# A memory-attention and FP4 feed-forward kernel on eight cores: its last stretch put in another order

## The chip, the cores and the metric

The kernel runs on the 8 cores of one Trainium2 chip. Each core has TensorE (PE: matmuls and transposes, results in the eight PSUM banks), VectorE (DVE), ScalarE (ACT), GpSimd (POOL) and SyncE (SP, which only issues transfers here). Each works through its own queue in order; semaphores tie them together. The metric is the device time in microseconds (us) of the slowest core.

## The reference, cut to what matters

A sequence of 4 x 1024 rows of 256 goes through a layer with a test-time memory (8 heads of 128, chunks of 64 rows), then through a feed-forward net with block-wise 4-bit quantisation. Both have a residual and a layer norm behind them:

```
x = _layernorm(x + attn(x))
x = _layernorm(x + ffn(x))

vals = silu(q @ w0) @ w1                       # retrieval, w0 and w1 per chunk and head
vals = rmsnorm(vals) * (mh_gamma + 1) * gate
out  = vals @ w_combine

gate = fp4(x) @ fp4(w_gate).T ; up = fp4(x) @ fp4(w_up).T      # 704 columns each
h    = silu(gate) * up
out  = fp4(h) @ fp4(w_down).T
# fp4: blocks of 16, scale = max|x| / 6, nearest of 0, .5, 1, 1.5, 2, 3, 4, 6 with sign
_layernorm(x) = (x - mean) / sqrt(var + 1e-5)
```

## The kernel before

Two cores share a sequence; each owns 512 output rows, four tiles of 128 rows (tile 0 to tile 3, `OWN = 4`). A long first part (until about 238 us) runs the memory: a loop over steps, two head groups (of four heads) to a tile. Retrieval trails it by one step, so when the loop ends the retrieval of the very last step (`RLAST`, tile 3's second head group) is still to be done, and with it tile 3's residual, norm and quantisation. The work that the change touches starts there.

**Retrieval of the last step**, a chain over four engines: `retrieve_x` (PE, L1377, in two pairs of heads), Silu into `ax` (ACT, L602), `retrieve_vals` (PE, L1389), squares into `vsq` (ACT, L606), their sum `vss` (DVE, L894), two small operations on POOL (power -1/2 into `vrs`, L402; times the gate into `vsc`, L404), the scaled values (DVE, L898), `retrieve_vT` (four transposes on PE, L1400), their eviction from PSUM into `vT_high` (ACT, L611), the remainder `vT_low` (DVE, L903), `combine` (PE, L1404), `residual` (DVE, L912). Behind it `ffn_tokens(3)` norms and quantises tile 3's rows; `turn(("end", 3))` transposes them (PE, L1357, evicted by ACT, L578) for tile 3's products.

**Feed-forward of a tile j**, its 704 hidden columns in two halves s (0: 384 columns, 1: 320). `hidden_half(j, s, part)` on PE (L1430) makes the gate product (part 0) or the up product (part 1). `silu_gate` and `ups_out` on ACT (L714, L721) bring them out of PSUM. `hidden(j, s)` on DVE (L1162) multiplies them and quantises the result in eight steps: product (L1177), block maxima (L939), inverse (L942), reciprocal (L948), scaling (L951), two additions that round (L955, L958) and the step back to values (L963). Between the scaling and the first of the additions stands a square on ACT (`square_hidden`, L597). `down_transposes(j, s)` on PE (L1595) turns the quantised halves, `h_transposed` on ACT (L728, lines L734 and L737) evicts them into `raw_up`, and `down(j, s)` on PE (L1605) multiplies by `wd`. `down(j, 0)` begins with an opening matmul that adds the residual `x1` into the bank through the identity (L1609); the product's matmuls are L1613.

**The final norm of a tile**, `result(j)` on DVE (L1185), is `layer_norm` (L914) in four steps: statistics from PSUM (L920), their aggregate (L923), variance plus epsilon (L926), then, after POOL has taken the power -1/2 (L413), the normalising step (L929) straight from PSUM into `x1`. SP then stores the tile (L359).

All orders in this stretch are written out by hand. DVE's is a list of `go(work, n)` (the next n steps of a piece of work) and `by_turns(a, b, steps=n)` (n times a step of each); `h31` is `hidden(3, 1)`, and so on.

Of the kernel before, what the change touches and what calls it, by code (L numbers as in the profile page):

```python
# [7 lines left out]
ALU = mybir.AluOpType  # L8
ACT = mybir.ActivationFunctionType
# [6 lines left out]
B, S, D = 4, 1024, 256  # L16
# [7 lines left out]
OWN = T // PARTS  # L24
# [21 lines left out]
def titans_attention_then_fp4_ffn(nc, window, own, store_g, retrieve_g, w_kv, w_q, w_step, w_mom, w_decay, w_gate,  # L46
                                  w_combine, mh_gamma, mem_w0, mem_w1, ff_gate, ff_up, ff_down, out):
    ctx = ExitStack()
    with ctx:
# [3 lines left out]
        def sem(name):  # L53
            return ctx.enter_context(nc.semaphore(name))
# [134 lines left out]
        bst, ymv, yve, yrs = ([sb(f"{name}_{j}", cols) for j in range(2)] for name, cols in (("bst", 6), ("ymv", 2), ("yve", 1), ("yrs", 1)))  # L189

        bank = [ctx.enter_context(nc.psum_tensor(f"bank{j}", [P, 512], F32)) for j in range(8)]
        b_h1, b_pred, b_T, b_mix, b_x, b_vals = (bank[j] for j in range(6))
# [45 lines left out]
        fw_q, turn_pe, turn_act = sem("fw_q"), sem("turn_pe"), sem("turn_act")  # L238
        f_x, f_xq, f_down, f_bn, f_out = (sem("f_" + n) for n in ("x", "xq", "down", "bn", "out"))

# [76 lines left out]
        def _(sp):  # L317
# [39 lines left out]
            for t in range(OWN):  # L357
                sp.wait_ge(f_out, t + 1)
                sp.dma_start(out[t * P:(t + 1) * P, :], x1_v[:, t, :]).then_inc(stored, 16)  # L359
# [3 lines left out]
        def _(pool):  # L363
# [101 lines left out]
            block_scale(3, 1)  # L465
            while norms[0] < 2 * OWN:
                layer_norm_scale()

        @block.scalar
        def _(act):  # L470
# [250 lines left out]
            def ups_out(j, s):  # L721
# [4 lines left out]
                nc.scalar.activation(ups[j % 2][s][:, 0:cols], up_bank[s][:, 0:cols], ACT.Copy).then_inc(f_up[s], 1)  # L726

            def h_transposed(j, s):  # L728
                act.wait_ge(f_hTp[s], j + 1)
                if j >= 2:  # L730
                    act.wait_ge(f_down, j - 1)
                m0, m1 = HT_BLOCKS[s]
                whole = m1 - m0 - (1 if s else 0)
                ins = nc.scalar.activation(hT[j % 2][:, m0:m0 + whole, :],  # L734
                                           hT_bank[s][:, 0:whole * P].rearrange("p (m n) -> p m n", m=whole), ACT.Copy)
                if s:
                    ins = nc.scalar.activation(hT[j % 2][0:LASTM, MT - 1, :], hT_bank[s][0:LASTM, whole * P:(whole + 1) * P], ACT.Copy)  # L737
                ins.then_inc(f_hT[s], 1)
# [4 lines left out]
            retrieve_x(RLAST)  # L743
            ups_out(1, 1)
            square_hidden(0, 0)
            retrieve_sq(RLAST)
            square_hidden(0, 1)
            turn(("end", OWN - 2))
            silu_gate(1, 0)
            ups_out(1, 0)  # L750
            ups_out(2, 1)
            retrieve_vT(RLAST)
            square_hidden(1, 1)
# [20 lines left out]
            for s in range(2):  # L774
                h_transposed(3, s)

        @block.vector
        def _(dve):
# [406 lines left out]
            def result(j):  # L1185
                dve.wait_ge(f_down, j + 1)
                yield from layer_norm(x1_v[:, j, :], f_bn, j, f_out, b_down[j][:, 0:D])

            rounds = [[hidden(j, s) for s in range(2)] for j in range(OWN)]
            results = [result(j) for j in range(OWN)]  # L1190
            (h00, h01), (h10, h11), (h20, h21), (h30, h31) = rounds
# [28 lines left out]
            by_turns(h20, h21, steps=4)  # L1220
            by_turns(h30, h20, steps=4)
            go(results[0], 1)
            by_turns(h31, h30, steps=4)
            go(results[1], 1)
            by_turns(h31, results[0], steps=2)
            go(h31, 2)
            go(results[0])
            go(results[1], 2)
            go(results[2], 1)
            go(results[1])  # L1230
            go(results[2])
            go(results[3])

        @block.tensor
        def _(pe):
# [359 lines left out]
            def down_transposes(j, s):  # L1595
# [7 lines left out]
                ins.then_inc(f_hTp[s], 1)  # L1603

            def down(j, s):  # L1605
                if s == 0:
                    if j >= 2:
                        pe.wait_ge((f_sig, f_up)[j - 2][0], (OWN, OWN - 1)[j - 2])
                    mm(b_down[j][:, 0:D], ident[:, :], x1_v[:, j, :], start=True, stop=False)  # L1609
                pe.wait_ge(f_hT[s], j + 1)  # L1610
# [15 lines left out]
            retrieve_x(RLAST, (1,))  # L1626
            hidden_half(1, 1, 1)
            retrieve_vals(RLAST)
            pe.wait_ge(dve_res, RLAST)
            turn(("end", OWN - 2))  # L1630
            hidden_half(1, 0, 0)
            hidden_half(1, 0, 1)
            hidden_half(2, 1, 1)
            retrieve_vT(RLAST)
            hidden_half(2, 1, 0)
            pe.wait_ge(turn_act, len(TURNS) + 1)
            combine(RLAST)
            hidden_half(2, 0, 0)
            hidden_half(2, 0, 1)
            for s in range(2):  # L1640
                down_transposes(0, s)
            for s in range(2):
                down(0, s)
# [7 lines left out]
            for j in range(1, OWN):  # L1651
                for s in range(2):
                    down_transposes(j, s)
                for s in range(2):
                    down(j, s)
# [48 lines left out]
```

## Time and profile before

| what | value |
|---|---|
| median of 3 runs (lowest, highest) | 282.84 us (282.79, 282.89) |
| the profiled execution's own time | 282.87 us |
| its span, first to last instruction, slowest core (core 3) | 281.1 us |
| spans of the eight cores | 279.0 to 281.1 us |
| granted TensorE clock, cores | 0.996 to 0.999 |
| busy in the span: PE, DVE, ACT, POOL | 269.4, 218.3, 142.6, 79.2 us |
| last computing instruction ends | 278.93 us |

In the rows below, times run from the start of core 3's span. A timeline row gives start, duration, engine, line, operation, the tiles out and in (buffer numbers left out, so `bank` is any PSUM bank), shapes, count, and in brackets how long the engine was idle before it and what released it. Merged rows (x8) give the start of the first and the time to the end of the last. A matmul in 32-bit floats has two records, so `x4` on L1439 is one `hidden_half`. The next matmul may start before the modelled end of the one ahead, so the spacing of PE's starts says what a piece costs.

### The profile page before, as it was taken

To read this page: it belongs to the slowest core of one execution; us is meant where nothing else is said; L and a number is where in the kernel's file an instruction comes from. 1 tells how busy PE (TensorE), PEld (TensorE's weight loads), DVE (VectorE), ACT (ScalarE), POOL (GpSimd) and SP (SyncE) were. 2 spreads that over 40 slices of the span, in tenths; PEclk is the share of its full clock that TensorE was granted. 3 is DMA by queue.
4 is the path that set the end of the run, shared out by engine and by line. 5 is a ranking of instruction groups with operands and counts; after the bars stand their busy time and mean duration, and the time that the engine had idled before them with its cause. 6 is when DMAs were issued, how large, how long until landed. Compare 5 with 4: busy or idle time off the path is not lost.

```text
span 281.1 us, 5528 instructions; the slowest of 8 cores (279.0 to 281.1 us)
## 1 busy us (share of the span) xinstructions
PE 269.4 (96%) x2098; PEld 238.7 (85%) x2098; DVE 218.3 (78%) x477; ACT 142.6 (51%) x346; POOL 79.2 (28%) x111
## 2 busy tenths in 40 slices
PE   7899999999899999999999999999999999998993
PEld 7689899999699999888999999989999996775762
DVE  0468996869987785794929989497966889899983
ACT  2687488887846651745262443426344342524430
POOL 4430110110211001052616516272353535320112
PEclk9999999999999999999999999999999999999999
DMA  6869802000000000000000000000000000000002
GB/s 114 215 190 291 282 2 77 0 0 2 0 2 0 2 3 0 2 0 2 0 2 0 2 1 2 2 0 0 2 1 2 1 2 0 2 0 0 3 0 75
DMA packets 8250, 9.04 MB, mean 32 GB/s; under 512 B 1888, under 2 KB 6688, under 8 KB 8224
## 3 DMA queue, kind: packets, MB, share of 16 engines
q1 hardware_dynamic: 8224, 8.69, 11.2%
q8 instruction: 17, 0.28, 0.4%
q14 instruction: 9, 0.07, 0.1%
HBM read 8.17 MB, written 0.52 MB: 31 GB/s over the span
## 4 chain that ended last, share of the span: by engine, by line
PE 70%; DVE 17%; issue 5%; ACT 3%; DMA 2%; POOL 1%; SPq 0%; POOLq 0%; DVEq 0%; ACTq 0%
PE bank L1286 14%; PE bank L1352 8%; PE bank L1319 8%; PE bank L1373 5%; PE bank L1385 5%; PE bank L1302 4%; PE bank L1331 4%; PE bank L1325 4%; PE bank L1422 4%; PE bank L1410 3%; PE bank L1396 3%; DMA W<-L_attn_w_kv 2%; DVE U L1021 2%; PE bank L1439 2%; DVE mom L1005 2%
## 5 line engine op out<-in xcount | busy, mean ns | idle before, releaser
L420 POOL TENSOR_TENSOR W<-U,w 128x512 f32<-128x512 f32 x32 | 41.0, 1280 | 33.7 <-DVE U L1021 33.7
L1021 DVE SCALAR_TENSOR_TENSOR U<-U,gates,mom 128x256 f32<-128x256 f32 x64 | 32.8, 552 | 0.0
L1286 PE MATMUL bank<-wkv_high,cur_high 128*128 128x512 f32 x64 | 28.0, 438 | 1.1 <-DVE wkv_low L799 0.5
L1005 DVE SCALAR_TENSOR_TENSOR mom<-mom,gates,bank 128x256 f32<-128x256 f32 x64 | 27.6, 472 | 0.4 <-PE bank L1422 0.4
L394 POOL CAST cur_high<-yT 128x256 fp32r<-128x256 f32 x10 | 5.4, 542 | 79.2 <-PE bank L1286 55.3
L1286 PE MATMUL bank<-wkv_low,cur_high 128*128 128x512 f32 x64 | 25.3, 395 | 0.0
L1286 PE MATMUL bank<-wkv_high,cur_low 128*128 128x512 f32 x64 | 25.3, 395 | 0.0
L1046 DVE SCALAR_TENSOR_TENSOR dh<-dsl,bank 128x512 f32<-128x512 f32 x12 | 8.2, 687 | 18.3 <-PE bank L1331 18.3
L1439 PE MATMUL bank<-wgu,raw_gate 128*128 128x320 f32 (+1 forms) x64 | 20.7, 464 | 0.6 <-ACT raw_gate L578 0.6
L402 POOL TENSOR_TENSOR vrs<-vss,neghalf 128x4 f32<-128x4 f32 x8 | 8.7, 1086 | 40.9 <-DVE vss L894 40.9
L563 ACT ACTIVATE W<-kk,token_weight 128x128 f32<-128x128 f32 x64 | 20.1, 389 | 0.0
L1331 PE MATMUL bank<-w1T,turned 128*128 128x128 f32 x128 | 17.9, 283 | 0.0
L1325 PE MATMUL bank<-w,turned 128*128 128x128 f32 x128 | 17.5, 280 | 0.0
L1325 PEld LDWEIGHTS bank<-w,turned 128*128 128x128 f32 x128 | 15.9, 191 | 1.2 <-ACT turned L621 0.5
L1302 PE MATMUL bank<-w,turned_k 128*128 128x128 f32 x128 | 16.9, 275 | 0.0
L583 ACT ACTIVATE qT<-bank 128x512 f32<-128x512 f32 x8 | 4.8, 599 | 23.8 <-PE bank L1373 23.8
L883 DVE TENSOR_TENSOR dp<-bank,lrg 128x512 f32<-128x512 f32 x16 | 11.0, 686 | 7.5 <-PE bank L1325 7.4
L1439 PEld LDWEIGHTS bank<-wgu,raw_gate 128*128 128x128 f32 x64 | 11.5, 190 | 6.0 <-ACT raw_gate L578 0.8
L1385 PE MATMUL bank<-qT,W 128*128 128x64 f32 x128 | 16.3, 270 | 0.3 <-DVE mom L1005 0.3
L1385 PEld LDWEIGHTS bank<-qT,W 128*128 128x128 f32 x128 | 15.6, 192 | 1.1 <-DVE mom L1005 0.8
L1373 PE MATMUL bank<-yT,wq 128*128 128x128 f32 x128 | 16.3, 280 | 0.0
L675 ACT ACTIVATE turned<-bank 128x512 f32<-128x512 f32 x8 | 4.8, 598 | 22.5 <-PE bank L1319 22.5
(193 smaller groups left out, 676.3 us busy)
## 6 DMA issues: line engine op xcount, KB each, us to landing
W<-L_attn_w_kv SPq DMA_DIRECT2D x2, 512.0 KB, 6.8
mom<-L_attn_w_combine SPq DMA_DIRECT2D x1, 1024.0 KB, 12.9
wq<-L_attn_w_q SPq DMA_DIRECT2D x1, 1024.0 KB, 14.2
raw_down<-L_ffn_w_down SPq DMA_DIRECT2D x1, 704.0 KB, 10.8
raw_gate<-L_ffn_w_gate SPq DMA_DIRECT2D x1, 640.0 KB, 6.3
raw_up<-L_ffn_w_up SPq DMA_DIRECT2D x1, 640.0 KB, 8.5
W<-L_attn_w_kv SPq DMA_DIRECT2D x2, 256.0 KB, 6.5
wgu<-window SPq DMA_DIRECT2D x1, 512.0 KB, 5.6
```

Source lines behind the costliest of these rows:

```text
L420: nc.gpsimd.tensor_tensor(W_v[:, h:h + 2, c, :], u, w01[:, None, :].broadcast_to([P, 2, 2 * DH]), ALU.add).then_inc(pool_W, 1)
L1005: nc.vector.scalar_tensor_tensor(out=mom_v[:, h, :], in0=mom_v[:, h, :], scalar=gates_v[:, h, chunk:chunk + 1], in1=dW_bank[pair][c][:, e ...
L1021: nc.vector.scalar_tensor_tensor(out=u_new, in0=u_old, scalar=gates_v[:, H + h, chunk:chunk + 1], in1=mom_v[:, h, :], op0=ALU.mult, op1=AL ...
L1286: ins = mm(dst[:, :], cur_v[load % 2][x][:, k, :], w[y][:, k, c0:c0 + GW], start=(k == 0 and j == 0), stop=(stop and k == KD - 1 and j == ...
L1302: ins = mm(b_h1[:, hs], turned_k[:, hs], w01[:, 0:DH], start=True, stop=True)
L1319: ins = tr(b_T[:, h * DH:(h + 1) * DH], src[:, h * DH:(h + 1) * DH], ident[:, :])
L1325: ins = mm(b_pred[:, hs], turned[:, hs], w01[:, DH:2 * DH], start=False, stop=(h == HPG - 1))
L1331: ins = mm(b_mix[:, hs], turned[:, hs], w1T[:, :], start=True, stop=True)
L1352: ins = mm(sum_bank[s][pair][:, (2 * e + layer) * DH:(2 * e + layer + 1) * DH], left[:, s, hs], right[:, hs], start=(i == 0 and layer == 0 ...
L1373: ins = mm(b_mix[:, h * DH:(h + 1) * DH], wq_v[:, k, c0:c0 + DH], yT_v[:, k, col:col + P], start=(k == 0), stop=(k == KD - 1))
L1385: ins = mm(b_x[:, q], W_v[:, hg * HPG + h, c, 0:DH], qT[hg][:, q], start=True, stop=True)
L1439: ins = mm(dst[:, 0:c1 - c0], xT[j][:, k, :], wgu[:, k, part * I_FF + c0:part * I_FF + c1], start=(k == 0), stop=(k == KD - 1))
```

## The change

It does four things, all behind the memory loop.

1. On PE, `turn(("end", 2))` and then `retrieve_vals(RLAST)` come ahead of `hidden_half(1, 1, 1)`; `retrieve_vT` comes ahead of `hidden_half(2, 1, 1)` and `combine` ahead of `hidden_half(2, 1, 0)`. On ACT, `ups_out(1, 1)` goes behind the turn, and `retrieve_vT` (the eviction) ahead of `ups_out(2, 1)`.
2. On PE, the opening matmul is a function of its own, `down_opened(j)`, and for tiles 1 to 3 it stands between the transposes of the two halves instead of behind both.
3. On DVE, the statistics and aggregates of the finished tiles 0 and 1, which were spread through tile 3's quantisation, go behind it, but for one statistics step (tile 0's), which stands behind the scaling step of `h31`.
4. The normalising steps of tiles 0 to 2 go from DVE to ACT, as `Identity` with a bias and a scale by row. POOL makes both: the power, and -mean times the power. They have small buffers of their own for each tile. Tile 3's norm stays on DVE and POOL as it was, with the semaphore `f_last`.

The diff, cut to its core:

```diff
 # GpSimd, behind block_scale(3, 1)
-            while norms[0] < 2 * OWN:
-                layer_norm_scale()
+            for j in range(OWN - 1):
+                pool.wait_ge(res_ve, j + 1)
+                nc.gpsimd.tensor_tensor(rrs[j][:, :], rve[j][:, :], neghalf[:, 0:1], ALU.pow).then_inc(res_rs, 1)
+                pool.wait_ge(res_rs, j + 1)
+                nc.gpsimd.tensor_scalar(rnb[j][:, :], rmv[j][:, 0:1], rrs[j][:, :], -1.0, ALU.mult, ALU.mult).then_inc(res_nb, 1)
+            layer_norm_scale()
 # ScalarE
+            def result(j):
+                act.wait_ge(res_nb, j + 1)
+                nc.scalar.activation(x1_v[:, j, :], b_down[j][:, 0:D], ACT.Identity, bias=rnb[j][:, 0:1],
+                                     scale=rrs[j][:, 0:1]).then_inc(f_out, 1)
...
             retrieve_x(RLAST)
-            ups_out(1, 1)
             square_hidden(0, 0)
             retrieve_sq(RLAST)
             square_hidden(0, 1)
             turn(("end", OWN - 2))
+            ups_out(1, 1)
             silu_gate(1, 0)
             ups_out(1, 0)
+            retrieve_vT(RLAST)
             ups_out(2, 1)
-            retrieve_vT(RLAST)
...
             for s in range(2):
                 h_transposed(3, s)
+            for j in range(OWN - 1):
+                result(j)
 # VectorE
             def result(j):
                 dve.wait_ge(f_down, j + 1)
-                yield from layer_norm(x1_v[:, j, :], f_bn, j, f_out, b_down[j][:, 0:D])
+                nc.vector.bn_stats(rst[j][:, :], b_down[j][:, 0:D]).then_inc(res_bn, 1)
+                yield
+                dve.wait_ge(res_bn, j + 1)
+                nc.vector.bn_aggr(rmv[j][:, :], rst[j][:, :]).then_inc(res_mv, 1)
+                yield
+                dve.wait_ge(res_mv, j + 1)
+                nc.vector.tensor_scalar(rve[j][:, :], rmv[j][:, 1:2], LN_EPS, None, ALU.add).then_inc(res_ve, 1)
+                yield
+
+            def last_result():
+                dve.wait_ge(f_down, OWN)
+                yield from layer_norm(x1_v[:, OWN - 1, :], f_bn, 0, f_last, b_down[OWN - 1][:, 0:D])
...
             by_turns(h30, h20, steps=4)
-            go(results[0], 1)
-            by_turns(h31, h30, steps=4)
-            go(results[1], 1)
...
+            by_turns(h31, h30, steps=4)
+            go(h31, 1)
             go(results[0], 1)
+            go(h31, 3)
 # TensorE
+            def down_opened(j):
+                if j >= 2:
+                    pe.wait_ge((f_sig, f_up)[j - 2][0], (OWN, OWN - 1)[j - 2])
+                mm(b_down[j][:, 0:D], ident[:, :], x1_v[:, j, :], start=True, stop=False)
...
             retrieve_x(RLAST, (1,))
-            hidden_half(1, 1, 1)
-            retrieve_vals(RLAST)
             pe.wait_ge(dve_res, RLAST)
             turn(("end", OWN - 2))
+            retrieve_vals(RLAST)
+            hidden_half(1, 1, 1)
...
             for j in range(1, OWN):
-                for s in range(2):
-                    down_transposes(j, s)
+                down_transposes(j, 0)
+                down_opened(j)
+                down_transposes(j, 1)
```

What it makes of two engines' queues is shown below; a row that only repeats the matmul ahead of it is left out.

TensorE, from the last pair of `retrieve_x` (`qT,W`) on, before: `raw_gate` and `wgu` are a `hidden_half`, `W,ax` the retrieved values, `ident,raw_gate` the turn of tile 2, `ident,ax` the transposed values, `vT` the combine.

```order
L1439 MATMUL bank<-wgu,raw_gate 128x320 [waits f_h1,turn_act]
L1396 MATMUL bank<-W,ax 64x128 [waits dve_res,act_ax]
L1365 MATMUL bank<-ident,raw_gate 128x128 [waits f_xq,dve_res]
L1439 MATMUL bank<-wgu,raw_gate 128x384 [waits f_sig0,turn_act]
L1439 MATMUL bank<-wgu,raw_gate 128x384 [waits f_h0,turn_act]
L1439 MATMUL bank<-wgu,raw_gate 128x320 [waits f_up1,turn_act]
L1319 MATMUL bank<-ident,ax 128x128 [waits dve_vn]
L1439 MATMUL bank<-wgu,raw_gate 128x320 [waits f_sig1,turn_act]
L1410 MATMUL bank<-wc_high,vT_high 128x256 [waits act_vT,turn_act]
```

The same place on TensorE after the change:

```order
L1390 MATMUL bank<-ident,raw_gate 128x128 [waits f_xq,dve_res]
L1421 MATMUL bank<-W,ax 64x128 [waits dve_res,act_ax]
L1464 MATMUL bank<-wgu,raw_gate 128x320 [waits f_h1,turn_act]
L1464 MATMUL bank<-wgu,raw_gate 128x384 [waits f_sig0,turn_act]
L1464 MATMUL bank<-wgu,raw_gate 128x384 [waits f_h0,turn_act]
L1344 MATMUL bank<-ident,ax 128x128 [waits dve_vn]
L1464 MATMUL bank<-wgu,raw_gate 128x320 [waits f_up1,turn_act]
L1435 MATMUL bank<-wc_high,vT_high 128x256 [waits act_vT,turn_act]
L1464 MATMUL bank<-wgu,raw_gate 128x320 [waits f_sig1,turn_act]
```

One `hidden_half` has gone from ahead of the values to behind them, and another from ahead of the transposed values to behind them.

VectorE, the end of tile 3's quantisation, before: `yT` is the quantised hidden half, `bst`, `ymv` and `yve` belong to the final norms.

```order
L963 TENSOR_TENSOR yT<-yT,h_scale 128x384 [waits f_hs0,f_hc10]
L920 BN_STATS bst<-bank 128x6 [waits f_down]
L951 TENSOR_TENSOR yT<-yT,h_inv 128x320 [waits f_hc11]
L923 BN_AGGR ymv<-bst 128x2 [waits f_bn]
L955 SCALAR_TENSOR_TENSOR yT<-raw_down,yT 128x320 [waits f_hsq1]
L926 TENSOR_SCALAR yve<-ymv 128x1 [waits dve_mv]
L958 SCALAR_TENSOR_TENSOR yT<-raw_down,yT 128x320 [waits f_hc11]
L963 TENSOR_TENSOR yT<-yT,h_scale 128x320 [waits f_hs1,f_hc11]
L929 TENSOR_SCALAR x<-bank,ymv,yrs 128x256 [waits pool_ln]
```

The same place on VectorE after the change:

```order
L981 TENSOR_TENSOR yT<-yT,h_scale 128x384 [waits f_hs0,f_hc10]
L969 TENSOR_TENSOR yT<-yT,h_inv 128x320 [waits f_hc11]
L1205 BN_STATS rst<-bank 128x6 [waits f_down]
L973 SCALAR_TENSOR_TENSOR yT<-raw_down,yT 128x320 [waits f_hsq1]
L976 SCALAR_TENSOR_TENSOR yT<-raw_down,yT 128x320 [waits f_hc11]
L981 TENSOR_TENSOR yT<-yT,h_scale 128x320 [waits f_hs1,f_hc11]
L1208 BN_AGGR rmv<-rst 128x2 [waits res_bn]
L1205 BN_STATS rst<-bank 128x6 [waits f_down]
L1211 TENSOR_SCALAR rve<-rmv 128x1 [waits res_mv]
```

One statistics step, an aggregate and a small addition have gone from ahead of the last `yT` step to behind it; a further statistics step, which stood eight rows higher, is gone from there too; no normalising step follows.

## Rows read from the trace of the kernel before

**Rows 1.** The page, its chain by engine and a GpSimd group (busy, mean ns).

```profile
PE 70%; DVE 17%; issue 5%; ACT 3%; DMA 2%; POOL 1%; SPq 0%; POOLq 0%; DVEq 0%; ACTq 0%
...
L420 POOL TENSOR_TENSOR W<-U,w 128x512 f32<-128x512 f32 x32 | 41.0, 1280 | 33.7 <-DVE U L1021 33.7
```

**Rows 2.** The timeline of TensorE, 241 to 260 us.

```profile
241.49 1.30 PE L1439 MATMUL bank<-wgu,raw_gate 128*128 128x320 f32 x4
242.72 1.09 PE L1396 MATMUL bank<-W,ax 128*64 128x128 f32 x16
...
244.02 3.82 PE L1439 MATMUL bank<-wgu,raw_gate 128*128 128x384 f32 x12
247.68 0.60 PE L1319 MATMUL bank<-ident,ax 128*128 128x128 f32 x4
...
253.18 0.82 PE L1602 MATMUL bank<-ident,yT 128*128 128x128 f32 x6
...
255.19 3.05 PE L1613 MATMUL bank<-wd,raw_up 128*128 128x256 f32 x12 [0.75 <-ACT raw_up L734]
...
259.19 4.97 PE L1439 MATMUL bank<-wgu,raw_gate 128*128 128x384 f32 x16 [0.58 <-ACT raw_gate L578]
```

**Rows 3.** The timeline of ScalarE, 241 to 255 us.

```profile
241.69 0.60 ACT L602 ACTIVATE ax<-bank 128x512 f32<-128x512 f32 x1 [0.40 <-PE bank L1385]
...
243.86 0.60 ACT L606 ACTIVATE vsq<-bank 128x512 f32<-128x512 f32 x1 [0.18 <-PE bank L1396]
...
248.31 0.60 ACT L611 ACTIVATE vT_high<-bank 128x512 fp32r<-128x512 f32 x1
...
254.27 0.48 ACT L726 ACTIVATE kk<-bank 128x384 f32<-128x384 f32 x1
254.64 0.49 ACT L734 ACTIVATE raw_up<-bank 128x384 f32<-128x384 f32 x1
```

**Rows 4.** The timeline of VectorE, 246 to 258 us.

```profile
246.79 0.69 DVE L898 TENSOR_TENSOR ax<-bank,vsc 128x512 f32<-128x512 f32 x1 [0.34 <-POOL vsc L404]
...
250.94 0.42 DVE L912 TENSOR_TENSOR x<-bank,x 128x256 f32<-128x256 f32 x1
...
257.58 0.42 DVE L963 TENSOR_TENSOR raw_gate<-raw_gate,x_scale 128x256 f32<-128x256 f32 x1
```

**Rows 5.** The timeline of TensorE, 264 to 277 us.

```profile
264.00 0.82 PE L1602 MATMUL bank<-ident,yT 128*128 128x128 f32 x6
...
272.16 0.55 PE L1602 MATMUL bank<-ident,yT 128*128 128x128 f32 x3
273.09 0.55 PE L1602 MATMUL bank<-ident,yT 128*128 128x128 f32 x3 [0.39 <-DVE yT L963]
273.48 0.60 PE L1609 MATMUL bank<-x,ident 128*128 128x256 f32 x2
273.91 2.95 PE L1613 MATMUL bank<-wd,raw_up 128*128 128x256 f32 x12
```

**Rows 6.** The timeline of VectorE, 271 to 279 us.

```profile
271.49 0.49 DVE L955 SCALAR_TENSOR_TENSOR yT<-raw_down,yT 128x320 f32<-128x320 f32 x1 [0.44 <-ACT raw_down L597]
...
272.55 0.49 DVE L963 TENSOR_TENSOR yT<-yT,h_scale 128x320 f32<-128x320 f32 x1
...
276.89 0.43 DVE L920 BATCH_NORM_STATS2 bst<-bank 128x6 f32<-128x256 f32 x1 [0.41 <-PE bank L1613]
...
278.39 0.54 DVE L929 TENSOR_SCALAR x<-bank,ymv,yrs 128x256 f32<-128x256 f32 x1 [0.66 <-POOL yrs L413]
```

**Rows 7.** The timeline of ScalarE, 273 to 274 us.

```profile
273.68 0.38 ACT L734 ACTIVATE raw_up<-bank 128x256 f32<-128x256 f32 x1 [0.44 <-PE bank L1602]
```

**Rows 8.** Two lines of GpSimd over the span: ns min/median/max, first and last start.

```profile
L413 POOL TENSOR_TENSOR yrs<-yve,neghalf x8: 548/558/807, 158.7 to 277.8; 128x1 f32<-128x1 f32 x8
...
L404 POOL TENSOR_TENSOR vsc<-vrs,lrg x8: 198/200/457, 134.0 to 246.6; 128x4 f32<-128x4 f32 x8
```

**Rows 9.** The stores of the four tiles, issue to landing.

```profile
DMA to landing us min/median/max: 1.7/1.7/1.8
```

More of the change, by code:

```diff
@@ L189, in titans_attention_then_fp4_ffn @@
         bst, ymv, yve, yrs = ([sb(f"{name}_{j}", cols) for j in range(2)] for name, cols in (("bst", 6), ("ymv", 2), ("yve", 1), ("yrs", 1)))
+        rst, rmv, rve, rrs, rnb = ([sb(f"{name}_{j}", cols) for j in range(OWN - 1)] for name, cols in (
+            ("rst", 6), ("rmv", 2), ("rve", 1), ("rrs", 1), ("rnb", 1)))
         bank = [ctx.enter_context(nc.psum_tensor(f"bank{j}", [P, 512], F32)) for j in range(8)]
@@ L238, in titans_attention_then_fp4_ffn @@
         fw_q, turn_pe, turn_act = sem("fw_q"), sem("turn_pe"), sem("turn_act")
-        f_x, f_xq, f_down, f_bn, f_out = (sem("f_" + n) for n in ("x", "xq", "down", "bn", "out"))
+        f_x, f_xq, f_down, f_bn, f_out, f_last = (sem("f_" + n) for n in ("x", "xq", "down", "bn", "out", "last"))
+        res_bn, res_mv, res_ve, res_rs, res_nb = (sem("res_" + n) for n in ("bn", "mv", "ve", "rs", "nb"))
         f_gu, f_sig, f_up, f_h, f_hsq, f_hq, f_hTp, f_hT, f_hs = (
@@ L357, in _ @@
             for t in range(OWN):
-                sp.wait_ge(f_out, t + 1)
+                if t < OWN - 1:
+                    sp.wait_ge(f_out, t + 1)
+                else:
+                    sp.wait_ge(f_last, 1)
                 sp.dma_start(out[t * P:(t + 1) * P, :], x1_v[:, t, :]).then_inc(stored, 16)
@@ L1186, in result @@
                 dve.wait_ge(f_down, j + 1)
-                yield from layer_norm(x1_v[:, j, :], f_bn, j, f_out, b_down[j][:, 0:D])
+                nc.vector.bn_stats(rst[j][:, :], b_down[j][:, 0:D]).then_inc(res_bn, 1)
[9 more added lines that the diff above has]
+                yield from layer_norm(x1_v[:, OWN - 1, :], f_bn, 0, f_last, b_down[OWN - 1][:, 0:D])
             rounds = [[hidden(j, s) for s in range(2)] for j in range(OWN)]
-            results = [result(j) for j in range(OWN)]
+            results = [result(j) for j in range(OWN - 1)]
             (h00, h01), (h10, h11), (h20, h21), (h30, h31) = rounds
@@ L1221, in _ @@
             by_turns(h30, h20, steps=4)
+            by_turns(h31, h30, steps=4)
+            go(h31, 1)
             go(results[0], 1)
-            by_turns(h31, h30, steps=4)
-            go(results[1], 1)
[L1225 to L1232, printed above, removed]
+            go(h31, 3)
+            by_turns(results[0], results[1], steps=2)
+            by_turns(results[2], results[1], steps=3)
+            go(last_result())
         @block.tensor
@@ L1603, in down_transposes @@
                 ins.then_inc(f_hTp[s], 1)
+            def down_opened(j):
+                if j >= 2:
+                    pe.wait_ge((f_sig, f_up)[j - 2][0], (OWN, OWN - 1)[j - 2])
+                mm(b_down[j][:, 0:D], ident[:, :], x1_v[:, j, :], start=True, stop=False)
             def down(j, s):
[L1606 to L1609, printed above, removed]
                 pe.wait_ge(f_hT[s], j + 1)
@@ L1626, in _ @@
             retrieve_x(RLAST, (1,))
-            hidden_half(1, 1, 1)
-            retrieve_vals(RLAST)
             pe.wait_ge(dve_res, RLAST)
             turn(("end", OWN - 2))
+            retrieve_vals(RLAST)
+            hidden_half(1, 1, 1)
             hidden_half(1, 0, 0)
             hidden_half(1, 0, 1)
+            retrieve_vT(RLAST)
             hidden_half(2, 1, 1)
-            retrieve_vT(RLAST)
-            hidden_half(2, 1, 0)
             pe.wait_ge(turn_act, len(TURNS) + 1)
             combine(RLAST)
+            hidden_half(2, 1, 0)
             hidden_half(2, 0, 0)
@@ L1641, in _ @@
                 down_transposes(0, s)
+            down_opened(0)
             for s in range(2):
```

## The prediction

> **What bounds the kernel now.** I read the page first, then the timelines of the three busy engines from 241 us on, side by side. The page's chain gives 70% of the span to TensorE and 17% to VectorE [rows 1]. That is a mean over stages, and the change touches the last 40 us alone, so the question there is who waits for whom. The timelines answer it. From 241.49 to 253.18 TensorE's starts follow each other with no idle time named [rows 2]: 11.69 us of work in a row. It then waits three times: 0.75 before tile 0's down product for ScalarE's eviction, 0.58 before tile 3's products at 259.19 for the turned rows [rows 2], and 0.39 at 273.09 for VectorE's last quantised half [rows 5]. VectorE has small waits only: 0.34 for POOL at 246.79 [rows 4], 0.44 for ScalarE at 271.49 [rows 6]. So the two engines take turns as the bound, and any gain must be carried past both.
>
> The end is a fixed chain. Tile 3's down product starts at 273.91 [rows 5], the statistics at 276.89, the normalising step at 278.39, ending at 278.93 [rows 6]; the store behind it lands 1.7 later [rows 9], and the span ends at 281.1. Nothing of that chain is changed, so the end moves exactly as the start of that product does. The sum is made against the profiled execution, 282.87 us, which is 1.77 more than its span and 0.03 above the median.
>
> **Part 1, the values ahead.** The last pair of the retrieval ends at about 241.66, since ScalarE's Silu starts at 241.69 and ends at 242.29 [rows 3]. Before, TensorE filled that time with a hidden_half from 241.49 and came to the values at 242.72, 0.43 after they could have begun [rows 2]. Now only the turn is there. Values and turn together took 244.02 - 242.72 = 1.30 and the values alone 1.09 at most, so the turn is 0.2 to 0.3: done at 241.79. The values start when the Silu is out, 242.29 plus 0.07 for the hand-over: 242.36. That is 0.36 earlier, and TensorE is idle for 0.57, a wait which was not there.
>
> From there the chain keeps its 0.36: the squares follow the values' end by 0.05 as before (243.86 after 242.72 + 1.09), the sum, POOL's two steps and the scaled values follow. VectorE stood waiting for POOL at 246.79, so this step really moves, to 246.43, and ends at 247.12. The transposes of the values came at 247.68, 0.20 behind the end of that step (246.79 + 0.69), as TensorE was still in a hidden_half. Now TensorE is there at 241.79 + 0.57 + 1.02 for the values + 1.22 for one hidden_half + 2.44 for two = 247.04; twelve records in 3.66 (244.02 to 247.68) give 1.22 for a hidden_half. It waits 0.14 and starts at 247.18 to 247.20: 0.48 earlier. The eviction started 0.03 behind the transposes (247.68 + 0.60, then 248.31 [rows 3]); with ups_out(2, 1) put behind it nothing is ahead of it, and it moves by 0.48 too. The combine keeps one hidden_half between it and the transposes, as before, so the residual at 250.94 [rows 4] moves by the same 0.48, and with it all that VectorE does until 264 us, as it has no wait for PE in that stretch.
>
> TensorE pays for this. Its work until tile 0's transposes is the same, plus 0.57 and 0.14 of waiting: they start at about 253.9, where they started at 253.18. Before, 0.75 of idle time followed. What ends it now? By TensorE's own work: three transposes take 0.39 until the next start (273.09 to 273.48), and three more add (0.82 - 0.55) = 0.27, so six take 0.66; the opening takes 0.43 (273.48 to 273.91) [rows 5]: 254.99. By ScalarE: ups_out(2, 0) needs the last hidden_half, over about 0.15 behind the transposes' start, so 254.1; the eviction behind it follows 0.37 later (254.27 to 254.64), takes 0.49 [rows 3], and TensorE goes on 0.06 behind it: 255.0. Both say 255.0 against 255.19: **0.19 earlier**. The old cover is used up. The turn of tile 3's rows then comes right behind the down product, at 0.19 earlier, as the quantised rows (257.58 + 0.42 [rows 4], less 0.48) wait for it. The 0.58 behind it stays, a round trip to ScalarE. From 259.00 to tile 3's first transposes (272.16, less 0.19: 271.97) TensorE's work is gapless.
>
> **Part 2, the opening between the transposes.** From 271.97 three transposes take 0.39 and the opening 0.43: it ends at 272.79. Before, the second group started at 273.09, 0.30 later. With 0.19 of that inherited, this part fills the old gap and wins **0.11**. The opening is then no longer between the transposes and the product: **0.43** more. The second group takes 0.39, so the product starts at 273.18, and the eviction of the first half (0.5 behind the first group) is out in time. For tiles 1 and 2 the same work only changes places: nothing.
>
> **Part 3, statistics behind the last quantisation.** Two statistics steps (0.43 each [rows 6], less where they overlap) and two small ones leave the way to the last yT step: 0.6 to 0.8. That step ended at 272.55 + 0.49 = 273.04; with the 0.48 of part 1 it would be out at 272.56 even unmoved, and TensorE comes for it at 272.79. So this part is worth nothing on top; it turns into slack of 0.8 (out at about 271.95). One statistics step stands in the wait of 0.44 for ScalarE's square, where it is covered.
>
> **Part 4, three norms on ScalarE.** Off VectorE, three steps of 0.54; on ScalarE, three of 0.38 to 0.5, the nearest row being 0.38 for an eviction of 128 x 256 [rows 7]. Both lie in the time in which TensorE makes the last product (2.95), so this is worth nothing either way. The Trainium skill, "ScalarE: Activation LUTs", in its rules for kernel authors, advises to put plain multiplications and additions on VectorE rather than ScalarE. The measured pair, 0.54 against 0.38 on the same shape out of PSUM, says the opposite here. By the same table's figures of about 0.3 us an ACTIVATE plus 0.83 ns an element an estimate would be 0.51 each; the sum stays as it is.
>
> POOL's queue is the danger in this part: three pairs of operations stand ahead of tile 3's own power. The first variance comes at about 272.4, an estimate: the last yT step's end plus 0.43 for a statistics step. A power is 0.55 to 0.81, the pair's second operation 0.20 to 0.46 by the nearest small row [rows 8], though as far as 1.28 by the far row of a large two-input operation [rows 1]; I take 0.56 + 0.25 + 0.2 for hand-overs = 1.0, nearest to the small ones. POOL is free at 275.4, and tile 3's power is due where it stood, 278.39 - 0.55 = 277.84, less 0.73: 277.1. The slack is 1.7.
>
> **Sum.** 0.19 + 0.11 + 0.43 = 0.73 earlier: 282.87 - 0.73 = 282.14, less the 0.03 to the median 282.1 us. That is 0.26% below the 282.84 before; about 0.2% (0.57 us, 282.27) is what a measurement of this kernel can tell from no change.
>
> **The rivals.**
> *The waiting is moved, not removed.* TensorE's two new waits come to 0.71, and I let the old 0.75 swallow them. If they are longer, or ScalarE reaches the eviction later behind ups_out(2, 0), the down product starts at 255.5 instead of 255.0 and every later step is TensorE's: 282.6. For it: TensorE is the bound behind 255, with nothing left to absorb. Against it: each hand-over was read from a row.
> *More comes through.* If TensorE's moved work packs tighter by 0.1 and ScalarE's eviction is not in the way, the old cover gives up to 0.4 more: 281.7. Against it: the two estimates for 255.0 agree.
> *The stage is not what it says.* If the last product was held by something else than the order of opening and transposes, part 2 gives only its 0.11, and the time is 282.5. Against it: no other release is named between 273.09 and 273.91.
> *POOL late, and slower.* At a pair cost of 1.57 POOL's queue reaches tile 3's power just in time; from 2.0 the time is over 283.4. At the far bound, 0.81 + 1.28 + 0.2 = 2.3, three pairs end at 279.3, 2.2 behind 277.1: 284.3. For it: an operation with two scalars by row and a factor stands in no late row. Against it: 0.2 to 0.46 for the small ones.
> The Trainium skill, "SBUF — State Buffer", section "Who interferes with whom", says that a GpSimd operation that reads SBUF and a VectorE operation with two SBUF inputs lock each other out for a whole instruction. By it these powers, which run behind VectorE's last such step, would take the minimum, 0.55 [rows 8], not the 0.81: a point against this rival.
>
> **Chances.** Forecast 0.58, the first rival and the third together 0.24, more 0.10, POOL or another late step 0.08. The forecast's own spread (0.2 to both sides) crosses 282.27 one time in eight: faster 0.61, same 0.31, slower 0.08. The range takes in the first three rivals' ends with a little more at the upper one, 281.6 to 282.8; the POOL case lies outside.
>
> **What would show it.** Right: the values 0.36 earlier with an idle time of 0.57 named for ScalarE's Silu, the scaled values' transposes 0.48 earlier, tile 0's transposes 0.7 *later*, its down product 0.2 earlier, no wait for VectorE at tile 3's second transposes, the last product 0.7 earlier, and POOL idle before tile 3's power. Wrong: a wait of TensorE over 0.2 before tile 0's down product, a wait of VectorE for PE before the residual, or a power of tile 3 that starts with no idle time before it.

## The result, and the profile after

| | before | after |
|---|---|---|
| median, us (lowest to highest) | 282.86 (282.62 to 282.94), 6 runs | 281.88 (281.83 to 282.00), 6 runs |
| ratio of the runs, 95% interval | 1 | 0.9967 (0.9957 to 0.9978) |
| forecast | | 282.1 (281.6 to 282.8) |
| span of the slowest core | 281.1 | 280.1 |

The kernel became 0.98 us faster; 0.73 was forecast. The two profiled executions differ by 0.22 before the change begins: the last pair of `retrieve_x` started at 240.65 and starts at 240.43. The rest of this text therefore measures from that start. The **stretch** runs from there to the start of tile 3's down product: 33.26 before, 32.40 after, 0.86 shorter. It is a sharp measure: over the eight cores of either execution it varies by 0.02. The **tail**, from that product's start to the end of the span, was 7.19 and is 7.27. What lands in the time is the sum of the two, which is 0.78 shorter. The 0.08 that the tail gives back lies in the last product: VectorE's statistics started 2.98 behind the product's start before [rows 5, 6] and start 3.07 behind it now, within 0.01 on all eight cores of either execution.

The medians of the experiments below leave out the few executions of 300 us and more, in which some cores were granted a much lower TensorE clock.

TensorE after the change, the timeline of core 7, the slowest (columns as in rows 2):

```profile
240.43 1.00 PE L1410 MATMUL bank<-qT,W 128*128 128x64 f32 x8
241.27 0.39 PE L1390 MATMUL bank<-ident,raw_gate 128*128 128x128 f32 x2
242.12 1.09 PE L1421 MATMUL bank<-W,ax 128*64 128x128 f32 x16 [0.46 <-ACT ax L613]
243.14 3.92 PE L1464 MATMUL bank<-wgu,raw_gate 128*128 128x320 f32 x12
246.94 0.66 PE L1344 MATMUL bank<-ident,ax 128*128 128x128 f32 x4
...
253.58 0.82 PE L1627 MATMUL bank<-ident,yT 128*128 128x128 f32 x6
254.24 0.60 PE L1633 MATMUL bank<-x,ident 128*128 128x256 f32 x2
254.71 3.05 PE L1639 MATMUL bank<-wd,raw_up 128*128 128x256 f32 x12
...
258.71 4.97 PE L1464 MATMUL bank<-wgu,raw_gate 128*128 128x384 f32 x16 [0.58 <-ACT raw_gate L589]
...
271.68 0.55 PE L1627 MATMUL bank<-ident,yT 128*128 128x128 f32 x3
272.06 0.60 PE L1633 MATMUL bank<-x,ident 128*128 128x256 f32 x2
272.50 0.49 PE L1627 MATMUL bank<-ident,yT 128*128 128x128 f32 x3
272.83 3.03 PE L1639 MATMUL bank<-wd,raw_up 128*128 128x256 f32 x12
```

Of the three waits before [rows 2, 5], the 0.75 ahead of tile 0's down product and the 0.39 at tile 3's second transposes have gone; the 0.58 ahead of tile 3's products stands. A wait of 0.46 for the Silu is new. The other engines, around the last yT step and the final norms, with the lines that answer to rows 4, 6 and 8 (VectorE, ScalarE, POOL):

```profile
246.19 0.69 DVE L916 TENSOR_TENSOR ax<-bank,vsc 128x512 f32<-128x512 f32 x1 [0.34 <-POOL vsc L411]
...
250.26 0.42 DVE L930 TENSOR_TENSOR x<-bank,x 128x256 f32<-128x256 f32 x1
...
270.14 0.49 DVE L973 SCALAR_TENSOR_TENSOR yT<-raw_down,yT 128x320 f32<-128x320 f32 x1 [0.19 <-ACT raw_down L608]
...
271.20 0.49 DVE L981 TENSOR_TENSOR yT<-yT,h_scale 128x320 f32<-128x320 f32 x1
...
275.90 0.43 DVE L938 BATCH_NORM_STATS2 bst<-bank 128x6 f32<-128x256 f32 x1 [2.86 <-PE bank L1639]
```

```profile
273.46 1.18 ACT L741 ACTIVATE x<-bank,rnb,rrs 128x256 f32<-128x256 f32 x2
274.96 0.56 ACT L741 ACTIVATE x<-bank,rnb,rrs 128x256 f32<-128x256 f32 x1 [0.31 <-POOL rnb L477]
```

```profile
272.23 0.57 POOL L475 TENSOR_TENSOR rrs<-rve,neghalf 128x1 f32<-128x1 f32 x1 [4.61 <-DVE rve L1211]
272.91 0.27 POOL L477 TENSOR_SCALAR rnb<-rmv,rrs 128x1 f32<-128x1 f32 x1
273.13 0.55 POOL L475 TENSOR_TENSOR rrs<-rve,neghalf 128x1 f32<-128x1 f32 x1
...
276.82 0.55 POOL L420 TENSOR_TENSOR yrs<-yve,neghalf 128x1 f32<-128x1 f32 x1 [1.90 <-DVE yve L944]
```

VectorE's last yT step is out at 271.69, and TensorE comes for it at 272.50: 0.81 of slack. VectorE then stands idle for 2.86 until the last product is done. ScalarE's norms end at 275.52, before that product does. POOL is idle for 1.90 ahead of tile 3's power.

One warning on the chain of waits. In order of time (start, length, what), its last part after the change reads:

```profile
274.66 0.27 POOL rnb L477
274.92 1.85 issue
276.78 0.60 POOLq L49
277.38 0.03 issue
277.40 0.54 DVE x L947
```

Read alone, it puts POOL's pairs on the path. The 1.85 called "issue" is the 1.90 in which POOL waited for VectorE, and VectorE for TensorE. The timelines say it, and an experiment below (e8) shows that POOL can be later by about as much before the time grows.

### The profile page after: what moved, and what is told of

The parts are those of the page before. It is cut to its first block, busy times and chain, and to the rows that moved or that the text cites. A ratio compares the mean times of both kernels' runs of the same rounds, so it can differ in the third digit from the quotient of the medians.

```text
span 280.1 us, 5531 instructions; the slowest of 8 cores (278.5 to 280.1 us)
## 1 busy us (share of the span) xinstructions
PE 268.7 (96%) x2098; PEld 238.1 (85%) x2098; DVE 216.8 (77%) x474; ACT 144.6 (52%) x349; POOL 79.5 (28%) x114
## 4 chain that ended last, share of the span: by engine, by line
PE 70%; DVE 16%; issue 5%; ACT 3%; DMA 2%; POOL 1%; SPq 0%; POOLq 0%; DVEq 0%; ACTq 0%
PE bank L1311 14%; PE bank L1377 8%; PE bank L1344 8%; PE bank L1398 5%; PE bank L1410 5%; PE bank L1327 4%; PE bank L1356 4%; PE bank L1350 4%; PE bank L1447 4%; PE bank L1435 3%; PE bank L1421 3%; DVE U L1039 2%; DMA W<-L_attn_w_kv 2%; PE bank L1464 2%; DVE mom L1023 2%
```

## The experiments

Twelve runs, in three groups: e1 to e4, e5 to e8, and e9 to e12. Each group ran on a chip of its own, with the kernel before beside it. The stretch and the tail are those of the profiled execution's slowest core, or of an undisturbed core where the text says so. In the first group TensorE was granted a lower clock on some cores late in most executions, the kernel before's among them (the last section has it). Their times (284.34 for the kernel before) say little, and these four are compared by the stretches of cores with the clock at 1.00. The executions in which every core kept a mean clock above 0.99 agree with that: the kernel before took 282.62 to 282.94 in four of them, e3_early 282.18 to 282.46 in seven, e4_no_early 282.28 and 282.45.

| run | parts in it | stretch | tail | time, us (before in the same group) |
|---|---|---|---|---|
| before | none | 33.26 | 7.19 | 282.86 |
| e1_open | 2 | 32.81 | 7.17 | by the stretch |
| e2_stats | 3 | 32.65 | 7.94 | by the stretch |
| e3_early | 1 | 32.78 | 7.16 | by the stretch |
| e4_no_early | 2, 3, 4 | 32.65 | 7.27 | by the stretch |
| e5_no_open | 1, 3, 4 | 32.39 | 7.42 | 281.93 (282.77) |
| e6_spread | 1, 2, 4 | 32.39 | 7.25 | 281.94 (282.77) |
| e7_norms_dve | 1, 2, 3 | 32.39 | 7.77 | 282.50 (282.77) |
| e8_pool_busy | all, POOL's queue longer | 32.40 | 8.51 | 283.30 (282.77) |
| e12_again | all | 32.41 | 7.25 | 282.12 (282.84) |
| e11_batched | all, norms on VectorE | 32.38 | 7.29 | 281.9 (282.84) |
| e9_gap | all, and more | 31.71 | 7.19 | 281.39 (282.84) |
| e10_split | all, and still more | 31.70 | 7.15 | 281.25 (282.84) |

**e1_open: part 2 alone.**

```diff
...
-                for s in range(2):
-                    down_transposes(j, s)
+                down_transposes(j, 0)
+                down_opened(j)
+                down_transposes(j, 1)
```

> The kernel before with part 2 alone (the opening matmul between the two groups of transposes, tiles 1 to 3). The yard for this run and the next ones is the stretch on TensorE from the start of the retrieval's last pair (240.65 before) to the start of tile 3's down product (273.91 before): 33.26 us before, 32.40 after the whole change. Theory (the two engines take turns as the bound): TensorE's second group of transposes still waits for VectorE's last half, so it starts as before, and only the opening behind it is gone: stretch 32.83, time 282.4. Rival, TensorE alone is the bound and the order of its own work changes nothing: 33.26, 282.85.

Measured: 32.81 on core 5 and within 0.02 of it on the six undisturbed cores, 0.45 shorter than before. TensorE still comes too early for VectorE's half, and what is saved is the opening behind it. The theory holds.

**e2_stats: part 3 alone.**

```diff
+            by_turns(h31, h30, steps=4)
+            go(h31, 1)
             go(results[0], 1)
-            by_turns(h31, h30, steps=4)
-            go(results[1], 1)
-            by_turns(h31, results[0], steps=2)
-            go(h31, 2)
+            go(h31, 3)
+            by_turns(results[0], results[1], steps=2)
             go(results[0])
-            go(results[1], 2)
...
```

> The kernel before with part 3 alone (the statistics and aggregates of tiles 0 and 1 behind tile 3's quantisation; all norms stay on VectorE). Theory: VectorE's last half is out 0.6 earlier, TensorE no longer waits 0.39 at tile 3's second transposes and goes through transposes and opening without a gap: stretch 32.6, time 282.2. Alone the part is worth as much as the gap; the prediction gave it nothing on top of the others, which both can be true. Rival, it is worth nothing anywhere, since TensorE bounds the end: 33.26, 282.85. Rival, it is worth its whole 0.6 to 0.8 whatever else is done: 32.5 to 32.6 here as well, and then the run that takes it out of the whole change must lose the same.

Measured, on core 5 with the clock at 1.00 (TensorE's timeline):

```profile
268.95 3.03 PE L1612 MATMUL bank<-wd,raw_up 128*128 128x256 f32 x12
271.91 0.87 PE L1601 MATMUL bank<-ident,yT 128*128 128x128 f32 x6
272.62 0.60 PE L1608 MATMUL bank<-x,ident 128*128 128x256 f32 x2
273.06 3.03 PE L1612 MATMUL bank<-wd,raw_up 128*128 128x256 f32 x12
```

The wait is gone: six transposes in a row, and the product 32.65 behind the retrieval's pair. Alone, the part is worth 0.61 of stretch. But the tail grew from 7.19 to 7.94, which takes all of it back and 0.14 more; e7 shows why.

**e3_early: part 1 alone.** The edit is the diff's two lists for TensorE and ScalarE up to the combine.

> The kernel before with part 1 alone (the retrieved values, the turned values and the combine ahead on TensorE and ScalarE). Theory: VectorE carries the 0.52 that the residual gains through to its last half, TensorE carries only 0.26; at tile 3's second transposes the old wait of 0.39 shrinks but VectorE still sets the end: stretch 33.26 - 0.52 = 32.74, time 282.3. Rival, TensorE's own gain is what counts: 33.26 - 0.26 = 33.00, 282.6.

Measured: 32.78, which is 0.48 shorter. TensorE's last waits:

```profile
271.91 0.55 PE L1602 MATMUL bank<-ident,yT 128*128 128x128 f32 x3
272.63 0.55 PE L1602 MATMUL bank<-ident,yT 128*128 128x128 f32 x3 [0.17 <-DVE yT L963]
```

VectorE sets the end here: the wait for it has shrunk from 0.39 to 0.17, as TensorE comes 0.26 earlier and VectorE's last half 0.48 (out 31.91 behind the retrieval's pair, against 32.39). The theory had 0.52 for VectorE, which was 0.04 too much.

**e4_no_early: parts 2, 3 and 4.** The change with TensorE's and ScalarE's old lists up to the combine.

> The whole change without part 1 (parts 2, 3 and 4). Theory: TensorE is the bound from tile 3's products on and has no gap at the end: stretch 32.6, as with part 3 alone, time 282.2. Rival, the parts add up (part 2 gives 0.43, part 3 another 0.6): 32.2, 281.8.

Measured: 32.65, the same as part 3 alone. So part 2 gives nothing on top of part 3, and part 1 gives 0.25 on top of both (32.65 to 32.40), which is TensorE's own gain ahead of tile 0's down product.

**e5_no_open: the change without part 2.**

```diff
-                down_transposes(j, 0)
+                for s in range(2):
+                    down_transposes(j, s)
                 down_opened(j)
-                down_transposes(j, 1)
```

> The whole change without part 2: the opening matmul stands behind both groups of transposes again. Theory: with VectorE's last half out early, TensorE has no gap into which the opening could go, so its place is worth nothing: stretch 32.40 to 32.45, time 281.9. Rival, the prediction's own term of 0.43 for the opening: 32.83, 282.3.

Measured: stretch 32.39, 281.93 us. The opening's place is worth nothing in the changed kernel. (The tail of 7.42 on the slowest core comes behind the product, between the start of tile 3's norm and the end of the span: 2.84 against 2.70 in the changed kernel. The other cores have tails of 7.22 to 7.39.)

**e6_spread: the change without part 3.**

```diff
+            go(results[0], 1)
             by_turns(h31, h30, steps=4)
-            go(h31, 1)
-            go(results[0], 1)
-            go(h31, 3)
...
+            go(results[1], 1)
+            by_turns(h31, results[0], steps=2)
+            go(h31, 2)
...
```

> The whole change with the statistics and aggregates of tiles 0 and 1 back in their old places amid tile 3's quantisation; the normalising steps stay on ScalarE. Theory: VectorE's last half comes 0.6 to 0.8 later, out 0.2 before or at the moment at which TensorE comes for it: stretch 32.40 to 32.50, time 281.9. Rival, part 3 carries 0.6 by itself: 33.0, 282.5.

Measured: stretch 32.39, 281.94 us. VectorE's last yT step and the transposes that take it:

```profile
271.89 0.49 DVE L981 TENSOR_TENSOR yT<-yT,h_scale 128x320 f32<-128x320 f32 x1
```

```profile
272.09 0.60 PE L1634 MATMUL bank<-x,ident 128*128 128x256 f32 x2
272.52 0.49 PE L1628 MATMUL bank<-ident,yT 128*128 128x128 f32 x3
```

The step is out at 272.38, TensorE comes at 272.52: 0.14 of slack are left of 0.81. Parts 2 and 3 are two ways to get rid of the same wait; with part 1 in, either is enough. Without both (e3) 0.38 is lost.

**e7_norms_dve: parts 1 to 3, the norms as before.** The kernel before with the three parts; the norms' list is that of e2_stats.

> Parts 1 to 3, with all four normalising steps on VectorE (part 4 undone). Theory: they lie in the time of the last down product, so nothing moves: stretch 32.40, time 281.9. Rival, the last statistics step has to queue behind tile 2's norm on VectorE, which would show as no idle time before it: 282.2 and more.

Measured: stretch 32.39, as expected, but 282.50 us, and a tail of 7.77 (7.71 to 7.91 over the cores, where the changed kernel has 7.19 to 7.29). The time alone is not clear of the kernel before (0.9990 of it, 0.9960 to 1.0021); the tails are. VectorE's timeline:

```profile
273.05 0.54 DVE L929 TENSOR_SCALAR x<-bank,ymv,yrs 128x256 f32<-128x256 f32 x1 [0.53 <-POOL yrs L413]
...
274.64 0.54 DVE L929 TENSOR_SCALAR x<-bank,ymv,yrs 128x256 f32<-128x256 f32 x1 [0.66 <-POOL yrs L413]
...
276.13 0.55 DVE L929 TENSOR_SCALAR x<-bank,ymv,yrs 128x256 f32<-128x256 f32 x1 [0.66 <-POOL yrs L413]
276.59 0.42 DVE L920 BATCH_NORM_STATS2 bst<-bank 128x6 f32<-128x256 f32 x1
```

The rival written into the expectation came true. The norms, which share two sets of buffers here, go to POOL and back one after the other, 1.5 us each, and the third ends behind the last product: the last statistics step starts with no idle time before it, 0.5 later than in the changed kernel (35.95 behind the retrieval's pair against 35.47). Before, this was hidden as tile 0's round trip ran amid the quantisation.

**e11_batched: the change, with the normalising steps on VectorE.**

```diff
                 nc.gpsimd.tensor_tensor(rrs[j][:, :], rve[j][:, :], neghalf[:, 0:1], ALU.pow).then_inc(res_rs, 1)
-                pool.wait_ge(res_rs, j + 1)
-                nc.gpsimd.tensor_scalar(rnb[j][:, :], rmv[j][:, 0:1], rrs[j][:, :], -1.0, ALU.mult, ALU.mult).then_inc(res_nb, 1)
...
             by_turns(results[2], results[1], steps=3)
+            for j in range(OWN - 1):
+                dve.wait_ge(res_rs, j + 1)
+                nc.vector.tensor_scalar(x1_v[:, j, :], b_down[j][:, 0:D], rmv[j][:, 0:1], rrs[j][:, :], ALU.subtract, ALU.mult).then_inc(f_out, 1)
```

(ScalarE's three norms are left out too.)

> The whole change, but the three normalising steps run on VectorE, behind all three statistics (own buffers for each tile kept; POOL makes the power alone, the bias falls away). It asks what part 4 is worth: e7_norms_dve ended 0.49 later than the whole change, since its three norms share two buffers and went to POOL and back one after the other. Theory: what counts is that the statistics of three tiles no longer wait for each other's power, not which engine normalises: VectorE is through with the norms 1 us before the last product ends, and the time is 281.9. Rival, ScalarE is what carries it: 282.4 as in e7_norms_dve.

Measured: 281.9 us, stretch 32.38, tail 7.29, like the changed kernel. VectorE:

```profile
272.94 1.47 DVE L1255 TENSOR_SCALAR x<-bank,rmv,rrs 128x256 f32<-128x256 f32 x3
275.89 0.43 DVE L934 BATCH_NORM_STATS2 bst<-bank 128x6 f32<-128x256 f32 x1 [1.48 <-PE bank L1638]
```

So it is not ScalarE that avoids the 0.5 of e7 but the batching: three statistics first, each with buffers of its own, then the norms in a row as POOL's powers come. The order and the buffers changed together against e7, so whether two sets of buffers would do with another order is not shown.

**e8_pool_busy: POOL's queue made late.**

```diff
+        SLOW = 9
+        slow = sb("slow", SLOW * P)
...
+            for k in range(SLOW):
+                nc.gpsimd.tensor_tensor(slow[:, k * P:(k + 1) * P], ident[:, :], ident[:, :], ALU.mult)
             layer_norm_scale()
```

> The whole change with nine extra multiplications of 128 x 128 on POOL between the third pair and tile 3's power (the extra results are used by nothing). It tests the price of the rival in which POOL's queue makes the end late. POOL had 1.90 of idle time before that power. If an extra costs 0.45, they make 4.05, which is 2.15 beyond the idle time: 284.0, slower than before, and every nanosecond past 1.90 lands in the time. Rival, tile 3's norm has other slack behind POOL: 281.9 to 283.

Measured: 283.30 us, 1.4 above the changed kernel and above the kernel before. POOL:

```profile
275.04 3.25 POOL L481 TENSOR_TENSOR slow<-ident 128x128 f32<-128x128 f32 x9
278.25 0.55 POOL L422 TENSOR_TENSOR yrs<-yve,neghalf 128x1 f32<-128x1 f32 x1
```

The 284.0 that was expected did not come. An extra cost 0.36, not 0.45, so the overshoot was smaller than written: with the start 0.16 later in this execution the power was due at 276.98 and came at 278.25, 1.27 late, and the span behind the retrieval's pair is 1.24 longer (40.91 against 39.67). The mechanism and the slack of about 1.9 are right, and past it all lands in the time.

**e9_gap: tile 1's transposes in the remaining wait.**

```diff
             turn(("end", OWN - 1))
+            for s in (1, 0):
+                down_transposes(1, s)
             pe.wait_ge(turn_act, len(TURNS) + 2)
...
 # ScalarE
             turn(("end", OWN - 1))
+            for s in (1, 0):
+                h_transposed(1, s)
             square_hidden(2, 1)
```

(and both are taken from their old places.)

> The whole change, and tile 1's two groups of transposes go into TensorE's wait of 0.58 ahead of tile 3's products, their evictions on ScalarE right behind the turn's. Theory: TensorE is the bound from tile 0's down product to the end, with 0.8 of slack on VectorE; the 0.66 of transposes costs at most 0.1 in the gap and is gone behind tile 3's products: stretch 31.8, time 281.3. Rival, VectorE sets the end (its last half comes at the same moment): 32.4, 281.9.

Measured: 281.39 us, 0.9951 of the kernel before (0.9939 to 0.9963), where the changed kernel had 0.9974 (0.9966 to 0.9983) on the same chip; stretch 31.71, 0.70 shorter. TensorE, ahead of tile 3's products and at the end, and VectorE's last yT step:

```profile
258.26 0.44 PE L1390 MATMUL bank<-ident,raw_gate 128*128 128x128 f32 x2
258.54 0.82 PE L1627 MATMUL bank<-ident,yT 128*128 128x128 f32 x6
259.28 4.97 PE L1464 MATMUL bank<-wgu,raw_gate 128*128 128x384 f32 x16
...
272.33 0.54 PE L1627 MATMUL bank<-ident,yT 128*128 128x128 f32 x3
```

```profile
271.77 0.49 DVE L981 TENSOR_TENSOR yT<-yT,h_scale 128x320 f32<-128x320 f32 x1
```

The six transposes fit into the wait: the products start 18.28 behind the retrieval's pair, as before. At the end the two engines meet: out at 272.26, taken at 272.33.

**e10_split: half a product in the other wait.**

```diff
...
             turn(("end", OWN - 2))
+            hidden_half(1, 1, 1, range(1))
             retrieve_vals(RLAST)
-            hidden_half(1, 1, 1)
+            hidden_half(1, 1, 1, range(1, KD))
...
```

> e9_gap, and half of hidden_half(1, 1, 1) (the matmul of the first 128 rows of its contraction) goes into TensorE's other new wait of 0.46, ahead of the retrieved values. Theory: with e9_gap the two engines meet, so another 0.5 of TensorE's time is worth at most 0.1, and VectorE comes to be waited for at tile 3's second transposes: stretch 31.7 to 31.85, time 281.2 to 281.35. Rival, TensorE alone: 31.3, 280.8.

Measured: 281.25 us, 0.9948 (0.9936 to 0.9960), not to be told from e9_gap; stretch 31.70. The expected size came, but not in the place expected. The values started at the same distance (1.69), the wait of 0.46 was filled, and TensorE came to the next step earlier, only to wait there:

```profile
247.16 0.65 PE L1344 MATMUL bank<-ident,ax 128*128 128x128 f32 x4 [0.40 <-DVE ax L916]
```

The transposes stand 6.51 behind the pair in both kernels. Here the chain of the retrieval is the bound, and TensorE's free time is only moved along it.

**e12_again: the changed kernel in the last group.**

> The changed kernel again, on the chip of the next three runs, so that these have it beside them: stretch 32.40, from its end to the span's end 7.27, time 281.9, 0.9 to 1.0 below the kernel before.

Measured: stretch 32.41 and tail 7.25 as expected, but 282.12 us, 0.72 below the kernel before, where 0.9 to 1.0 was expected. The retrieval's pair started at 240.94 in it, half a microsecond later than in the first profile of the same kernel. So of the 0.98 in the first comparison 0.78 is seen behind the pair. The rest is taken for the spread of the first 240 us, which the change does not touch; the 0.72 here speaks for it.

## Why the prediction was right, and where not

The time (282.1 for a measured 281.88 and 282.12), the direction and the mechanism of part 1 hold. Behind the retrieval's pair 0.73 was worked out and 0.78 came. Several terms were off, some of them in opposite directions, so the closeness is in part luck. By its own steps:

- *VectorE has small waits only.* It had one of 1.00 as well, for ScalarE's square ahead of the first rounding step at 243.71. No term of the sum rests on it.
- *The values 0.36 earlier, with a new wait of 0.57.* They start 1.69 behind the pair against 2.07: 0.38. The wait is 0.46, as the turn ahead of it took 0.39 and not 0.2 to 0.3.
- *The transposed values and the residual 0.48 earlier.* The transposes start 6.51 behind the pair against 7.03, 0.52 earlier, but took 0.66 instead of 0.60. The residual is 0.46 earlier (9.83 against 10.29).
- *Tile 0's transposes 0.7 later, its down product 0.19 earlier.* 13.15 against 12.53: 0.62 later; 14.28 against 14.54: 0.26 earlier. The gain is 0.07 larger than worked out because TensorE's new waits held its transposes up less than the 0.71 of the sum. The order of events, TensorE's start later and the product's earlier, came as told, and e4 confirms the size: part 1 is worth 0.25 on top of the others. Alone (e3) it is worth 0.48, which the prediction did not work out.
- *Part 2 wins 0.11 + 0.43, part 3 nothing on top.* That part 3 is worth nothing on top of part 2 is right (e6). But e5 shows that part 2 too is worth nothing on top of part 3; together they are worth 0.38 (e3 against the whole), and not 0.54. Part 1 was given 0.19 in the sum and is worth 0.48 alone, so the total came out nearly right and the attribution did not. The step that failed is "this part fills the old gap and wins": TensorE had a gap there only as long as VectorE was late, and part 3 alone removes it. I subtracted the parts in the order in which I came to them.
- *Three transposes take 0.39 until the next start.* The second group took 0.33 (272.50 to 272.83), the term that was over-sized; with the 0.07 above it makes the 0.13 between the 0.73 worked out and the 0.86 measured.
- *The end moves exactly as the start of that product does.* It does not: 0.08 of the 0.86 is lost in the product. The two go together over the runs. Where TensorE takes VectorE's half within 0.07 of its being out (before, e1, e3, e9), the second transposes take 0.38 to 0.39 and the statistics start 2.98 to 3.02 behind the product's start. Where the half has been out for 0.14 or more (the changed kernel, e4, e6), it is 0.33 and 3.07. Why is open.
- *Part 4 is worth nothing either way.* This step was wrong. True of the engine (e11), it is not true of the part: with part 3 and the old norms the end comes 0.5 later (e7), and it is the statistics in a row, with buffers for each tile, that take this away. I had costed where the norms run and not how many round trips to POOL stand in a row.
- *POOL's slack of 1.7 at a pair cost of 1.0.* A pair costs 0.90 (272.23 to 273.13), the slack is 1.90, and e8 shows its price past that point. The rival did not occur.
- *VectorE's slack of 0.8.* 0.81.
- The Trainium skill's advice in "ScalarE: Activation LUTs", rules for kernel authors, to keep plain arithmetic on VectorE decided nothing here: with VectorE or ScalarE doing the norms the time was the same within 0.2 us (281.9 and 282.12). The estimate of 0.51 an ACTIVATE by its figures is near the 0.56 that ScalarE took for a norm (the row at 274.96); the eviction's 0.38 of rows 7 was too low a neighbour. VectorE takes 0.54 for one (three in a row took 1.47 in e11). So ScalarE is not the faster of the two, as the prediction had read from rows 6 and 7.
- By "SBUF — State Buffer", "Who interferes with whom", in the Trainium skill the powers should take the minimum behind VectorE's last operation with two SBUF inputs: the trace agrees, 0.57 and 0.55.

## What to carry to other kernels

When two engines take turns as the bound, the worth of an edit is what it adds to the others, not a number of its own: two edits that remove the same wait are worth it once, so take one out of the whole as well as adding it alone. An edit that puts one engine's work in one piece can put round trips in a row elsewhere: count the trips between the last input and the final step. What worked here was all statistics first, each with buffers of its own, and the norms behind them. After such a change, look for the wait that is left on the engine which now bounds (here 0.58 of TensorE, filled by six transposes that were ready: 0.7 us), and stop when the two engines meet.

## What was not expected of the hardware

In the first group of runs TensorE's granted clock fell late in the kernel, on pairs of neighbouring cores, with no idle time just ahead of it. Core 6 of e1_open (stretch, engine time and count, clock, DMA share, GB/s):

```profile
258.00:262.00 4.00, 3.46 (x11) 1.00 0.01 2
262.00:264.00 2.00, 2.00 (x10) 0.90 0.00 0
264.00:268.00 4.00, 4.00 (x17) 0.81 0.02 4
268.00:272.00 4.00, 4.00 (x20) 0.81 0.00 0
```

The clock was 1.00, the upper of its two levels (2.4 GHz), until about 263, and then 0.81, between the two (the lower is 1.2 GHz). TensorE was busy all of the time from 258.54 on when it fell, and it stayed at 0.81 to the end of TensorE's work. Core 6 lost 1.6 us of stretch by it (34.42 against the 32.81 of core 5, which kept 1.00). Counted as a core with a mean clock below 0.99, 27 of 31 executions of the kernel before had it in that group (two of them among those of 300 us and more), all ten of e1_open and of e2_stats, eight of ten of e4_no_early, but three of ten of e3_early. On the other two chips it was 4 of 29 and none of 17 for the kernel before. Whether part 1, which changes when TensorE idles, makes it less likely can't be told from one group on one chip; none of the verdicts above rests on it.
